# A fused conv mixer and mixture-of-experts block: narrower column tiles in two matmuls, softplus on another engine, and a new order of steps

### What is the reference?

```python
x = x + conv_mixer(ln_c(x))            # x: 16 images, 64 channels, 16x16, f32
t = to_tokens(x)                       # 16 x 256 tokens of 64
x = from_tokens(t + moe(ln_t(t)))

# conv_mixer, by token, 128 inner channels, 8 heads of 16, 16 states:
z, xBC, dt = split(W_in @ x)
dt  = softplus(dt + dt_bias)
xBC = silu(depthwise_conv3x3(xBC) + conv_b)      # 128 + 32 channels
KV  = einsum('bln,blhd->bhnd', Bm, xs * dA)      # dA = dt * exp(A_log)
y   = (einsum('bln,bhnd->blhd', Cm, KV) + xs * D) * silu(z)
out = layernorm(y) @ W_out.T                     # 128 -> 64, the output projection

# moe, 8 experts, gates of the two best by softmax:
out = sum_e gate_e * (gelu(t @ W1[e] + b1[e]) @ W2[e] + b2[e])   # 64 -> 128 -> 64, the second layer is W2
```

### What does the change do?

The second layer of the experts (`d`) and the output projection (`pj`) had two matmuls, each with 64 output columns of the array; now they have four with 32 columns each, over the same input. Softplus goes from VectorE to GpSimd except for its first three operations, with a polynomial of five coefficients in place of seven terms. The copy `bcp` out of PSUM goes from VectorE to ScalarE. The list of steps is laid out anew throughout; its beginning is shown.

```diff
@@ PLAN @@
 PLAN = """
-busy0 busy0 busy0 busy0 busy0 busy0 busy0 busy0 sq0 busy0 tb0 tw0 tap0 busy0 ta0 busy0 busy0 sm0 busy0 se0 busy0
-tr0 tT0 ve0 ini0 sq1 sq2 pw0 wa0 te0 tf0 busy0 dtv0 rx0 sm1 wae0 rb0 wb0 se1 xn0 ex0 sf00 tr1 wbe0 cv00 sq3 ea0
-ve1 nm0 pw1 bd0 cv10 bcp0 sf10 rx1 k00 cv20 k10 k20 nT0 xs00 rb1 xs10 z0 xn1 bcs0 xt00 dtv1 sz00 bd1 v00 sz10
-xt10 ne0 bcp1 bt0 cv01 k01 v10 ex1 btc0 k11 kv0 cv11 kvc0 k21 sf01 bcs1 y0 sm2 cv21 se2 y00 gs00 y10 tr2 xs01
-c00 ve2 gs10 xs11 sf11 ps0 pw2 cf0 xt01 stc0 stt0 z1 gst0 rx2 dtv2 rb2 pwg0 sz01 pj0 xn2 sz11 v01 xt11 rxg0 bd2
-v11 pc0 rbg0 bcp2 bt1 x20 cv02 btc1 k02 sq20 s20 k12 kv1 s2e0 t20 cv12 ve20 ex2 kvc1 pw20 k22 y1 rx20 rt00 cv22
...
+busy0 busy0 busy0 busy0 busy0 busy0 busy0 busy0 sq0 busy0 tb0 busy0 tw0 tap0 busy0 ta0 busy0 busy0 sm0 busy0 se0
+busy0 tr0 tT0 ini0 ve0 sq1 pw0 wa0 tf0 te0 busy0 sm1 rx0 dtv0 se1 rb0 ex0 tr1 ea0 wb0 xn0 wae0 sf00 cv00 wbe0
+ve1 sf10 nm0 bd0 cv10 bcp0 k00 pw1 cv20 dtv1 rx1 k10 ex1 k20 nT0 xs00 xs10 z0 sf01 bcs0 xt00 sz00 sf11 busy0 v00
+xt10 sz10 bt0 v10 rb1 btc0 sq2 kv0 xn1 ne0 bd1 kvc0 sm2 bcp1 sq3 y0 se2 cv01 y00 y10 gs00 tr2 cv11 ve2 gs10 k01
+pw2 ps0 k11 rx2 c00 stc0 rb2 dtv2 stt0 cv21 xn2 ex2 gst0 cf0 k21 pwg0 bd2 xs01 pj0 sf02 bcp2 rxg0 k02 sf12 pc0
+rbg0 xs11 z1 x20 bcs1 cv02 k12 sq20 sz01 s20 k22 xt01 s2e0 sz11 t20 xt11 ve20 bcs2 bt1 cv12 btc1 v01 pw20 v11
+rt00 kv1 cv22 kvc1 th0 rx20 rt10 rt20 y1 xs02 rb20 xs12 y01 z2 xt02 xn20 sz02 gs01 y11 cwt0 u00 cwc0 sz12 gw0
...
@@
         dtp = two("dtp", [P, NT, NH])
+        dtq2 = two("dtq2", [P, NT, NH])
+        dtm = two("dtm", [P, NT, NH])
+        dto = two("dto", [P, NT, NH])
+        dte = two("dte", [P, NT, NH])
         dA = two("dA", [P, NT, NH])
@@
         bc_ps, bcp_in, bc_conv, bc_in = count("bc_ps"), count("bcp_in"), count("bc_conv", TAPS), count("bc_in")
-        dt_dve, dt_exp = count("dt_dve", 17), count("dt_exp")
+        dt_dve, dt_exp, dt_pool = count("dt_dve", 6), count("dt_exp"), count("dt_pool", 12)
         x_ps, z_ps = count("x_ps", 2), count("z_ps", 2)
@@
+        ATANH = [2.0 * a for a in (1.0000000039388746, 0.33333157967539767, 0.20012426861771102, 0.1398070941680168,
+                                   0.1408732863454966)]
@@ gpsimd @@
+                elif step == "sf1":
+
+                    c, q = dt_pool, dtq[p][:]
+                    pool.wait_ge(dt_dve.sem, dt_dve.at(g, 6))
+                    pool.tensor_tensor(q, dts[p][:], dts[p][:], ALU.mult).then_inc(c.sem, 1)
+                    pool.wait_ge(c.sem, c.at(g, 1))
+                    pool.tensor_tensor(dtq2[p][:], q, q, ALU.mult).then_inc(c.sem, 1)
+                    pool.tensor_scalar(dtp[p][:], q, ATANH[1], ATANH[0], ALU.mult, ALU.add).then_inc(c.sem, 1)
+                    pool.tensor_scalar(dto[p][:], q, ATANH[3], ATANH[2], ALU.mult, ALU.add).then_inc(c.sem, 1)
+                    pool.tensor_scalar(dtm[p][:], dtv[p][:], 0.0, None, ALU.max).then_inc(c.sem, 1)
+                    pool.wait_ge(c.sem, c.at(g, 2))
+                    pool.tensor_scalar(dte[p][:], dtq2[p][:], ATANH[4], None, ALU.mult).then_inc(c.sem, 1)
+                    pool.wait_ge(c.sem, c.at(g, 6))
+                    pool.tensor_tensor(dte[p][:], dte[p][:], dto[p][:], ALU.add).then_inc(c.sem, 1)
+                    pool.wait_ge(c.sem, c.at(g, 7))
+                    pool.tensor_tensor(dte[p][:], dte[p][:], dtq2[p][:], ALU.mult).then_inc(c.sem, 1)
+                    pool.wait_ge(c.sem, c.at(g, 8))
+                    pool.tensor_tensor(dte[p][:], dte[p][:], dtp[p][:], ALU.add).then_inc(c.sem, 1)
+                    pool.wait_ge(c.sem, c.at(g, 9))
+                    pool.tensor_tensor(dte[p][:], dte[p][:], dts[p][:], ALU.mult).then_inc(c.sem, 1)
+                    pool.wait_ge(c.sem, c.at(g, 10))
+                    pool.tensor_tensor(dte[p][:], dte[p][:], dtm[p][:], ALU.add).then_inc(c.sem, 1)
+                    if g == 0:
+                        pool.wait_ge(i_act, ACT_EXPA)
+                    if g > 1:
+                        pool.wait_ge(v_in.sem, v_in.at(g - 2, 2))
+                    pool.wait_ge(c.sem, c.at(g, 11))
+                    pool.tensor_tensor(dA[p][:], dte[p][:], expA[:].unsqueeze(1).broadcast_to([P, NT, NH]),
+                                       ALU.mult).then_inc(c.sem, 1)
                 elif step == "pwg":
@@ scalar @@
+                elif step == "bcp":
+                    if g < 2:
+                        act.wait_ge(i_pool, POOL_PAD[g])
+                    else:
+                        act.wait_ge(bc_conv.sem, bc_conv.at(g - 2, TAPS))
+                    act.wait_ge(bc_ps.sem, bc_ps.at(g, 1))
+                    act.activation(bcp[p][:, 1:1 + HH, 1:1 + WW], b2[:, 0:L].rearrange("p (h w) -> p h w", h=HH),
+                                   ACT.Copy).then_inc(bcp_in.sem, 1)
@@ vector @@
-            def softplus(part, g):
-
-                p, c = g % 2, dt_dve
-
-                def after(k):
-                    dve.wait_ge(c.sem, c.at(g, k))
-
-                def term(k, m):
-                    after(7 + k)
-                    dve.scalar_tensor_tensor(out=dtp[p][:], in0=dtp[p][:], scalar=1.0 / m, in1=dtq[p][:],
-                                             op0=ALU.add, op1=ALU.mult).then_inc(c.sem, 1)
-
-                if part == 0:
-                    dve.wait_ge(dt_exp.sem, dt_exp.at(g, 1))
-                    dve.tensor_scalar(dtd[p][:], dtu[p][:], 2.0, None, ALU.add).then_inc(c.sem, 1)
-                    after(4)
-                    dve.reciprocal(dtd[p][:], dtd[p][:]).then_inc(c.sem, 1)
-                    after(5)
-                    dve.tensor_tensor(dts[p][:], dtu[p][:], dtd[p][:], ALU.mult).then_inc(c.sem, 1)
-                    after(6)
-                    dve.tensor_tensor(dtq[p][:], dts[p][:], dts[p][:], ALU.mult).then_inc(c.sem, 1)
-                    after(7)
-                    dve.tensor_scalar(dtp[p][:], dtq[p][:], 1.0 / 13.0, None, ALU.mult).then_inc(c.sem, 1)
-                    for k, m in enumerate((11, 9)):
-                        term(k + 1, m)
-                else:
-                    for k, m in enumerate((7, 5, 3)):
-                        term(k + 3, m)
-                    dve.tensor_scalar(dtv[p][:], dtv[p][:], 0.0, None, ALU.max).then_inc(c.sem, 1)
-                    after(13)
-                    dve.scalar_tensor_tensor(out=dtp[p][:], in0=dtp[p][:], scalar=1.0, in1=dts[p][:],
-                                             op0=ALU.add, op1=ALU.mult).then_inc(c.sem, 1)
-                    after(15)
-                    dve.scalar_tensor_tensor(out=dtp[p][:], in0=dtp[p][:], scalar=2.0, in1=dtv[p][:],
-                                             op0=ALU.mult, op1=ALU.add).then_inc(c.sem, 1)
-                    if g == 0:
-                        dve.wait_ge(i_act, ACT_EXPA)
-                    if g > 1:
-                        dve.wait_ge(v_in.sem, v_in.at(g - 2, 2))
-                    after(16)
-                    dve.tensor_tensor(dA[p][:], dtp[p][:], expA[:].unsqueeze(1).broadcast_to([P, NT, NH]),
-                                      ALU.mult).then_inc(c.sem, 1)
 
             def route(part, g):
@@
                     if g > 1:
-                        dve.wait_ge(dt_dve.sem, dt_dve.at(g - 2, 16))
+                        dve.wait_ge(dt_pool.sem, dt_pool.at(g - 2, 12))
@@
-                elif step == "bcp":
-                    if g > 1:
-                        dve.wait_ge(bc_conv.sem, bc_conv.at(g - 2, TAPS))
-                    dve.wait_ge(bc_ps.sem, bc_ps.at(g, 1))
-                    dve.tensor_copy(bcp[p][:, 1:1 + HH, 1:1 + WW],
-                                    b2[:, 0:L].rearrange("p (h w) -> p h w", h=HH)).then_inc(bcp_in.sem, 1)
                 elif step in ("k0", "k1", "k2"):
                     convolve(int(step[-1]), g)
-                elif step in ("sf0", "sf1"):
-                    softplus(int(step[-1]), g)
+                elif step == "sf0":
+
+                    dve.wait_ge(dt_exp.sem, dt_exp.at(g, 1))
+                    dve.tensor_scalar(dtd[p][:], dtu[p][:], 2.0, None, ALU.add).then_inc(dt_dve.sem, 1)
+                    dve.wait_ge(dt_dve.sem, dt_dve.at(g, 4))
+                    dve.reciprocal(dtd[p][:], dtd[p][:]).then_inc(dt_dve.sem, 1)
+                    dve.wait_ge(dt_dve.sem, dt_dve.at(g, 5))
+                    dve.tensor_tensor(dts[p][:], dtu[p][:], dtd[p][:], ALU.mult).then_inc(dt_dve.sem, 1)
                 elif step in ("v0", "v1"):
                     q = int(step[-1])
                     if g > 1:
                         dve.wait_ge(kv_ps.sem, kv_ps.at(g - 2, 1))
-                    dve.wait_ge(dt_dve.sem, dt_dve.at(g, 17))
+                    dve.wait_ge(dt_pool.sem, dt_pool.at(g, 12))
@@ tensor @@
                     for q in range(2):
-                        ins = pe.matmul(pr[0][C * q:C * q + C, :], wo[:], g_[p][:, q, :], start=True, stop=True)
+                        for c in range(0, C, BC):
```

(19 more changed lines are left out.)

### Where does the old version spend its time?

How to read it: one execution, slowest core, us unless ns; L and a number is a source line. 1 busy time by engine, 2 the same in 40 slices (tenths; PEclk the granted TensorE clock), 3 DMA queues, 4 the chain that set the end, 5 groups by cost and what they waited for, 6 DMA issues and landing times.

```text
span 179.3 us, 2932 instructions
## 1 busy us (share of the span) xinstructions
PE 152.0 (85%) x966; PEld 61.2 (34%) x966; DVE 121.2 (68%) x330; ACT 95.0 (53%) x182; POOL 64.5 (36%) x83
## 2 busy tenths in 40 slices
PE   6930499999899999798899997895889699999960
PEld 2410334445444545343343443232232222223210
DVE  1640087899779899769999988995446973353461
ACT  1600524591662678746857674673474655855430
POOL 7430012000060300146530260652655623588580
PEclk9995589999999999999999999999999999999997
DMA  4604200000000000891000199020693025950004
GB/s 107 165 15 96 83 4 0 0 2 0 4 2 0 4 0 7 212 225 37 0 0 0 35 238 207 5 60 7 175 216 79 0 62 139 218 119 0 4 0 117
DMA packets 8344, 11.84 MB, mean 66 GB/s; under 512 B 3842, under 2 KB 7306, under 8 KB 7306
## 3 DMA queue, kind: packets, MB, share of 16 engines
q1 hardware_dynamic: 7152, 11.05, 26.9%
q10 hardware_dynamic: 1178, 0.61, 1.3%
HBM read 10.48 MB, written 1.18 MB: 65 GB/s over the span
## 4 chain that ended last, share of the span: by engine, by line
PE 63%; DVE 15%; issue 8%; DMA 5%; POOL 3%; ACT 3%; SPq 0%; DVEq 0%; POOLq 0%; ACTq 0%
PE pm L1014 14%; PE pe L1137 7%; PE pe L1124 6%; PE pe L1014 5%; PE pm L1137 4%; PE pm L1124 4%; DMA gates<-cwd 4%; PE pr L1141 3%; DVE tmp L909 3%; PE pm L1024 2%; PE pr L1075 2%; POOL acc L419 1%; DVE lg L671 1%; PE pm L1032 1%; PE pm L991 1%
## 5 line engine op out<-in xcount | busy, mean ns | idle before, releaser
L419 POOL TENSOR_TENSOR acc<-acc,tmp 128x512 f32<-128x512 f32 x27 | 34.3, 1276 | 26.1 <-DVE tmp L909 25.6
L585 ACT ACTIVATE hid<-pe,b1T 128x512 f32<-128x512 f32 x48 | 30.2, 681 | 12.5 <-PE pe L1124 12.3
L1124 PE MATMUL pe<-fst,w 64*128 64x512 f32 x96 | 26.9, 635 | 2.3 <-ACT hid L585 2.3
L909 DVE SCALAR_TENSOR_TENSOR tmp<-pe,b2T,gates 128x512 f32<-128x512 f32 x24 | 17.9, 746 | 13.9 <-PE pe L1137 12.6
L1137 PE MATMUL pe<-hid,w 128*64 128x512 f32 x96 | 25.8, 613 | 1.5 <-DVE tmp L909 1.5
L1014 PE MATMUL pm<-pad,wT 64*128 64x512 f32 x108 | 25.1, 600 | 0.0
L384 POOL TENSOR_TENSOR r<-ve,halves 128x8 f32<-128x8 f32 x4 | 6.6, 1662 | 40.9 <-DVE dtp L624 21.1
L612 DVE SCALAR_TENSOR_TENSOR bcc<-bcp,cw_bc,bcc 128x256 f32<-128x256 f32 x32 | 15.4, 482 | 1.0
L585 ACT ACTIVATE hid<-pm,b1T 128x512 f32<-128x512 f32 x16 | 10.1, 686 | 6.8 <-PE pm L1124 5.3
L1014 PEld LDWEIGHTS pm<-pad,wT 64*128 64x128 f32 x108 | 9.9, 185 | 11.0 <-issue 11.0
L402 POOL TENSOR_TENSOR rg<-ge,halves 128x8 f32<-128x8 f32 x4 | 6.6, 1642 | 18.5 <-DVE ge L863 18.5
(11 more groups left out here) (221 smaller groups left out, 249.6 us busy)
## 6 DMA issues: line engine op xcount, KB each, us to landing
gates<-cwd SPq DMA_DIRECT2D x16, 512.0 KB, 7.3
xin<-in_x_dram SPq DMA_DIRECT2D x7, 128.0 KB, 2.9
out_dram<-acc SPq DMA_DIRECT2D x7, 128.0 KB, 2.8
w<-in_L_ffn_W_dram SPq DMA_DIRECT2D x2, 256.0 KB, 3.4
w<-in_L_ffn_W_dram ACTq DMA_DIRECT2D x1, 256.0 KB, 4.4
xin<-in_x_dram ACTq DMA_DIRECT2D x1, 128.0 KB, 2.7
cwd<-cwS SPq DMA_DIRECT2D x4, 32.0 KB
out_dram<-acc ACTq DMA_DIRECT2D x1, 128.0 KB, 2.5
```

The lines of the kernel that those rows point to most:

```text
L419: pool.tensor_tensor(acc[p][:], (x2 if e == 0 else acc)[p][:], tmp[ln][e % 2][:], ALU.add).then_inc(summed[ln].sem, 1)
L585: act.activation(hid[ln][e % 2][:, q, :], expert_banks(g)[q][:], ACT.Gelu, bias=b1T[:, e:e + 1]).then_inc(hid_in[ln].sem, 1)
L909: dve.scalar_tensor_tensor(out=tmp[ln][e % 2][:], in0=expert_banks(g)[2][:], scalar=b2T[:, e:e + 1], in1=gates[p][:, e, :], op0=ALU.add, o ...
L1124: ins = pe.matmul(expert_banks(g)[q][:], w1[half, e, :], fst[p][half, :], start=True, stop=True)
```

### What were the times without the change?

| | before |
|---|---|
| time, median of 3 runs (lowest to highest) | 181.52 us (181.01 to 182.63) |
| the profiled execution: its own time, its span | 181.16 us, 179.3 us |
| busy: TensorE, VectorE, ScalarE, GpSimd | 152.0, 121.2, 95.0, 64.5 us |
| mean granted TensorE clock | 0.966 |

### What was expected?

TensorE was taken to bound most of the kernel, busy 152.0 of 179.3 us, with a large hole at the start. Sum: 181.5 - 10 (start) - 1.5 (VectorE relief) + 0.5 (GpSimd) = 170.5 us, range 167.0 to 174.5.

### What happened to the run time?

Faster: a run takes 5.3% less time than it did.

| | before | changed |
|---|---|---|
| time, median (lowest to highest) | 181.86 us (181.01 to 182.63) | 172.59 us (171.43 to 174.28) |
| the profiled execution: its own time, its span | 181.16, 179.3 us | 172.26, 170.4 us |
| busy: TensorE, VectorE, ScalarE, GpSimd | 152.0, 121.2, 95.0, 64.5 us | 150.1, 112.5, 93.2, 81.3 us |
| mean granted TensorE clock | 0.966 | 0.987 |

The changed kernel takes 0.947 of the time before (95% interval 0.9394 to 0.9546): faster, inside the stated range. The ratios in this document and their intervals go by fast executions alone (the one of 174.28 us, at a lower granted clock, is left out here), while the medians take in all, so a ratio need not be the quotient of two medians.

What follows compares the result with a forecast made beforehand.

Steps and rivals of the forecast that it cites:

- The start: Before group 0's convolution: moving group 2's square behind it ends ScalarE's wait; convolution 9.0 us earlier, up to 2 more, taken as 10.
- Nearly all should reach the end: From first convolution to the kernel's end: TensorE holds 63% of the last-ending chain, so nearly all of the 10 us arrives.
- The work taken off VectorE: Softplus and the copy, four groups: some 10 us of VectorE busy time, mostly hidden, worth perhaps 1.5 us.
- GpSimd's cost: Softplus on GpSimd: twelve dependent operations, under 5.5 us a group, in front of expert sums; 0.5 us given back.
- The narrow tiles: Second expert layer and output projection at 32 columns: neutral, the same streamed columns in the same time.
- The rival: Four narrow matmuls run two at a time: 36 steps cost about 0.9 us more each, about 203 us; slower given 0.03.

Runs made afterwards that it cites:

- the second comparison: The changed kernel run again beside its version with 64-column tiles on one chip: 171.32 us, ratio 0.9416, against 170.39 us, ratio 0.9341, with 64 columns.

### Why was the prediction right, and which of its terms were not?

**The main cause: one in-order queue stood behind a transfer that nobody needed yet.** In the kernel before, ScalarE waited 10.4 us for the images of group 2, which only a later group needs, and behind that wait stood the weight copy and the norm's factor of group 0. TensorE idled 9.71 us. Moving the squares of groups 2 and 3 to a later place in the old list, with no other change, took the time from 182.56 to 171.54 us (ratio 0.934, 0.9258 to 0.9422). That is at least the whole measured gain of the change (from 181.86 to 172.59 us, ratio 0.947, in one comparison, and 0.9416 in another), and the tiles, softplus and the rest of the order were not in it. The Trainium skill, "TensorE: Matmul & The Clock Gate", in the table at its head, calls the queue of ScalarE a strict first-in-first-out queue; the trace agrees, with the weight copy at 19.70 us right behind the square at 19.16, though the matmuls that make its input had ended at about 9.6 us.

**The start: right, and sized right.** I forecast that the first convolution would begin 10 us sooner, between bounds of 9 (the same distance from the norm's factor to the convolution, at the half clock) and 11. The convolution began 10.75 us sooner in the changed kernel and 11.56 with the two steps moved. The clock of the start stayed at the full 2.4 GHz level: the granted clock was 1.00 from 10 to 30 us, against 0.68 and 0.81 in the two halves of that stretch in the kernel before, where TensorE idled for 9.71 us from 10.67 us on. So the upper bound was the nearer one.

**"Nearly all should reach the end": right for the wait, wrong for the change.** I expected what the convolution gains at the start to reach the end of the kernel nearly whole. With the two squares moved and nothing else, 11.4 of 11.56 us reached the end of the profiled span. With the whole change, 8.9 of 10.75 did.

**The term that was missing: the price of the new order.** I priced the new list of steps only at its first lines. With the old work in it (softplus and the copy on VectorE, tiles of 64 columns), it took 175.53 us, 4.0 more than the old list with two steps moved. TensorE waited 4.8 us between the first convolution and group 0's gates, where it waited 0.9 in the other. The longest of these waits, 2.1 us, was for a product of group 0 that stood in VectorE's queue behind group 1's softplus: the fault that the change removes on ScalarE, an in-order queue with a later group's work in front, stood anew on VectorE. That is read from the trace; no run moved group 1's softplus alone. Around that wait, from 24 to 34 us, TensorE's granted clock was 0.83, and 1.00 in the other kernel. This was the step of the prediction that failed: a list laid out anew is a change of its own all along the span, not only where a wait vanishes.

**The work taken off VectorE: mis-sized, and for a reason that I had not seen.** I gave it 1.5 us, less 0.5 for GpSimd's new work. From the new list with the old work (175.53 us) to the new list with softplus on GpSimd and the copy on ScalarE, still with wide tiles (170.36 us on the same chip), the time fell by 5.2 us. With softplus alone put back on VectorE, the changed kernel took 175.24 us, against 172.59 and, in the second comparison, 171.32 with softplus on GpSimd. So the move is worth much more than 1 us, but at least in part as a cure for what the new list brought: with eleven operations fewer, group 1's softplus no longer holds up group 0's product (TensorE waits 0.2 us for it instead of 2.1 and 1.8 in the two kernels with softplus on VectorE), and the granted clock from 24 to 34 us is 1.00 instead of 0.83 in both. The two together, new list and moved work, end where the two moved steps alone already stood: 170.36 against 171.54 us, the latter with executions from 169.75 to 172.38. What moving softplus would be worth in the old list was not tried. GpSimd's cost was sized well: the twelve operations ran from 14.30 to 19.06 us in group 0, 4.8 us (I said under 5.5). But I put the 0.5 us on the expert sums, and the visible price lay elsewhere: the computing of group 1's norm factor stood behind them on GpSimd, and the first Silu of group 0 came 9.72 us after the start of the convolution instead of 8.86 with softplus put back.

**The narrow tiles: nearly neutral, but on the dear side.** I had put them at nothing. A step of the experts' second layer takes the same time either way, 0.86 us right after another such step and 0.99 to 1.01 after a step of the first layer. The Trainium skill, "TensorEngine Tiling (Array Packing)", Key Properties, says that changing the tiling mode drains TensorE, while changing the tile does not; the trace agrees, with 0.13 to 0.15 us more after a step of another mode, at 32 columns as at 64. The rival, that the four matmuls run two at a time and the kernel takes about 203 us, is refuted by the same 0.86 us. Still, the kernel with 32 columns took 171.32 us and the one with 64 columns 170.39 on one chip (ratios to the kernel before 0.9416 and 0.9341). In their profiles the difference sits in the later landing of group 0's gates (8.3 us after their issue against 7.3) and in a stage at a lower clock, not in the matmuls; and executions with 32 columns that kept a mean granted clock of 0.994 or 0.995 still took 170.74 to 171.34 us, above the median with 64 columns, so the clock is not the whole of it. That the difference follows from the tiles is shown by the comparison; by what way is not shown.

The sum, then, by medians: about -11 us for the wait, +4.0 for the rest of the new order, -5.2 for the work moved off VectorE, +0.9 for the narrow tiles. That makes -11.3, against -11.35 measured in the second comparison (182.67 to 171.32) and -9.3 in the first. I had -10, nothing, -1.0 and nothing. The wait was foreseen and well sized; that the rest came out near is luck, as the +4.0 that I left out and the -5.2 that I put at -1.0 nearly cancel.

### What carries over to other kernels?

Look first for an engine that waits for a transfer while later steps in its queue already have what they need; moving two steps gave here all that a rewritten order, work moved to other engines and new tiles gave together. Then read a new order for the same fault on the other engines: here group 1's softplus came to stand ahead of group 0's product. When a change carries a new order, run the order alone and the smallest edit of the old order beside it: they part what a removed wait gives from what the reordering takes. Work taken off a busy engine is worth what the order makes of it: here 5.2 us in an order that waited for that engine; in the old order it was not tried.

### What did the runs show of the hardware that I had not expected?

Two forms of the same matmul step that take the same time (0.86 and 0.99 to 1.01 us) made kernels that differ by about 0.9 us. With 32 columns, the stage from 112 to 124 us of the changed kernel ran at a granted clock of 0.86 in both profiles, a mean between the levels of 1.2 and 2.4 GHz, and with 64 columns at 1.00 in both, although TensorE's idle time ahead of it was alike (1.34 and 0.80 us against 1.33 and 0.80). With 32 columns and softplus on VectorE the same stage stayed at the full clock, so the tiles alone do not bring it about; and four of six executions of the changed kernel in the second comparison had a mean granted clock of 0.994 or 0.995 and still took 170.74 to 171.34 us. The expert gates of group 0, four transfers of 512 KB, were read 8.2 to 8.5 us after their issue in the three traces with 32 columns and 6.9 to 7.8 in the five with 64; why is open.

In group 0 an operation of GpSimd on 128x64 took 0.24 to 0.44 us, and the chain of twelve 4.8 us, so about 0.4 us an operation with its wait; on VectorE such operations took 0.19 to 0.23 us.
